# A two-direction selective scan: half of the input products moved from GpSimd to TensorE

## The chip, the cores and the metric

One Trainium2 chip, all 8 cores, f32 throughout. The metric is device time in microseconds (us) of the slowest core. The cores don't exchange data: each computes both scans of one of the two images and a quarter of that image's output rows. The engines are TensorE (PE; its weight loads PEld), VectorE (DVE), ScalarE (ACT), GpSimd (POOL) and SyncE (SP), whose queue issues most DMAs.

## The reference

```python
x1 = einsum('ij,bcj->bci', spiral_eye, x).transpose(0, 2, 1)     # (2, 4096, 256), a permutation
m1 = mamba(layernorm(x1), m1_params)                              # forward
m2 = mamba(layernorm(flip(x1)), m2_params)                        # backward
out = conv_1x1(concat(despiral(m1), despiral_r(m2)))              # permutations again

def mamba(u, ...):                       # D_IN = 512 channels, DS = 16 states, L = 4096 tokens
    x, z = split(u @ in_proj)
    x = silu(conv1d_4taps(x) + conv_b)
    dt, Bs, Cs = split(x @ x_proj)       # 16 + 16 + 16
    delta = softplus(dt @ dt_w + dt_b)
    # per channel d and state s, along the tokens t:
    #   h = h * exp(delta * A[d, s]) + (delta * x) * Bs[t, s]
    #   y = sum over s of h * Cs[t, s]
    return ((y + x * D) * silu(z)) @ out_proj
```

## The kernel before

**Tiles.** Tokens come in chunks of T = 512. A *unit* n is one chunk of one direction; there are 16, eight forward, then eight backward. A unit has 16 *steps* s, and g = 16 n + s counts steps through the run. A step treats two states (a pair) for half of the channels, that is 2 states x 2 tiles of 128 channels = 4 *blocks* of 128 channels x 512 tokens. Steps 0 to 7 are the lower half of the channels, 8 to 15 the upper.

**A step of the scan.** SP loads B and C of the pair, broadcast to 128 partitions (`load_b`, `load_c`). GpSimd writes u * B for the four blocks into a buffer of `hb` (L1270; u = delta * x is made twice a unit by `times_step`, L1208). ScalarE writes exp(delta * A) for each block into one of the four PSUM banks `da_ps` (L1133). VectorE scans (L1335), h into the bank, for the last one or two blocks into `hb`. VectorE multiplies the blocks in banks by C into `hb` (L1341), GpSimd those in `hb` (`times_c`, L1199). ScalarE saves the last column of h as the state of the next unit (`save_low`, `save_high`, L1000, L1007). TensorE turns the 128x128 pieces to token-major and adds them up over the states in `y_ps` (`sum_block`, L810, 16 transposes a step), and `skips` adds x * D (L824).

**What sets the order.** Every engine has a program written by hand, in order, with semaphores between them. TensorE sums step g-3 in its step g (LAG = 3). `hb` has RING = 5 buffers: GpSimd writes the product of step g after `summed` tells that step g-5 is summed. GpSimd's `times_c` of step g-3 stands ahead of its product of step g (C_LAG = 3). ScalarE's exponential of a block waits until the bank is free, and VectorE's scan until the exponential and the product are there. C loads go into a ring of 4, B loads into a ring of 2; SP's queue is in order too.

**The front of the next unit** runs in between. `STEPS` names the step in which TensorE makes each product and ScalarE takes it: `x0` to `x3` (in_proj, L776), `c0` to `c3` (convolution as products with diagonals, 4 taps, L786), `proj` (B, C and dt, L792), `d0` to `d3` (dt, 16 rows, L797). All go through two banks `g_ps`; `make` waits until the product before the last has been taken. ScalarE applies SiLU in step 5 (`silu_x`, L1026, with a table load before and after) and softplus in steps 8 to 14 (L1036, L1039); VectorE finishes delta (`step_sizes`, L1314).

**The permutations.** Besides, each core finds the row of each of its one-hot rows with small bf16 products (`f`, L728), gathers the rows with indirect DMAs, normalises them, and checks the one-hot matrices: ScalarE counts one piece of them in 192 of the 256 steps (`count`, L977). After the loop the last output rows are gathered, gated and projected.

## Time and profile before

| | |
|---|---|
| Time, median of 3 runs | 1908.65 us (1905.81 to 1909.76) |
| Profiled execution: its own time | 1905.59 us |
| its span, slowest core (7) | 1903.8 us |
| other cores | 1895.6 to 1903.5 us |
| granted TensorE clock, mean by core | 0.794 (core 7) to 0.834 (core 1) |
| busy: GpSimd, VectorE, ScalarE, TensorE | 1733.7, 1703.1, 1452.0, 1390.6 us |
| DMA | 463 MB, 243 GB/s in the mean |

One execution is taken by the hardware profiler on every core; a row tells of the slowest, core 7. The span goes from the first to the last instruction. Busy is the time in which an engine had at least one instruction under way. An instruction's duration holds its latency, so that the starts of two neighbours lie closer together than a duration. "Idle before" is the time in which an engine did nothing ahead of such an instruction, with what ended it. A window of 107 us covers about one unit.

### The profile page before, as it was taken

The numbers are of one execution on the slowest core, as the hardware profiler recorded it, in microseconds if no ns is written. First come the engines' busy times: TensorE is split into PE (matmuls) and PEld (weight loads), VectorE is DVE, ScalarE is ACT, GpSimd is POOL, SyncE is SP. The second block draws the span as 40 slices with busy tenths as digits, with TensorE's granted clock in tenths as the row PEclk, the third lists the DMA queues.
The fourth block names the chain that finished last, engine by engine and source line by source line (L and its number), as shares of the span: only waits on it lengthen the run. The fifth ranks groups of instructions, "written<-read, shape, count | busy, mean of one in ns | idle before, by whom it ended". The sixth has DMA issues, their size and how long they took to land.

```text
span 1903.8 us, 25032 instructions; the slowest of 8 cores (1895.6 to 1903.8 us)
## 1 busy us (share of the span) xinstructions
PE 1390.6 (73%) x7554; PEld 970.1 (51%) x7554; DVE 1703.1 (89%) x1891; ACT 1452.0 (76%) x3194; POOL 1733.7 (91%) x671
## 2 busy tenths in 40 slices
PE   1667786878868685775879776787879787776565
PEld 1224555555655564444556554555556555545444
DVE  0049999999999999989999999999999999999994
ACT  3367788777877878787887888788887888787763
POOL 0059999999999999999999999999999999999994
PEclk9868896866769697786768888877778777888798
DMA  8858888788888878878878879888888878887542
GB/s 257 288 159 267 248 265 262 224 274 267 245 255 249 268 241 255 252 237 254 250 259 241 258 245 279 255 245 255 251 252 253 258 245 258 264 252 217 179 166 83
DMA packets 149888, 463.22 MB, mean 243 GB/s; under 512 B 19920, under 2 KB 41680, under 8 KB 149744
## 3 DMA queue, kind: packets, MB, share of 16 engines
q1 hardware_dynamic: 141072, 444.59, 75.9%
q0 software_dynamic: 5120, 10.52, 1.9%
q10 hardware_dynamic: 3552, 6.42, 1.0%
q8 instruction: 62, 1.02, 0.2%
q14 instruction: 82, 0.67, 0.1%
HBM read 434.20 MB, written 27.26 MB: 242 GB/s over the span
## 4 chain that ended last, share of the span: by engine, by line
DVE 25%; issue 21%; PE 19%; POOL 13%; ACT 11%; DMA 8%; SPq 1%; DVEq 0%; ACTq 0%; POOLq 0%
DVE da_ps L1335 13%; POOL arena L1270 8%; PE g_ps L786 8%; DVE arena L1341 8%; DMA arena<-bc_scr 6%; PE y_ps L810 4%; POOL arena L1199 3%; ACT da_ps L1133 3%; DVE arena L1335 3%; PE g_ps L776 3%; DVE arena L1314 2%; PE g_ps L797 1%; PE y_ps L824 1%; DMA arena<-spiral_dram 1%; SPq L588 1%
## 5 line engine op out<-in xcount | busy, mean ns | idle before, releaser
L1270 POOL TENSOR_TENSOR arena<-arena 128x2048 f32<-128x2048 f32 x256 | 1159.4, 4529 | 13.4 <-PE y_ps L810 5.4
L1335 DVE TENSOR_TENSOR_SCAN da_ps<-da_ps,arena 128x512 f32<-128x512 f32 x708 | 879.2, 1273 | 59.9 <-ACT da_ps L1133 52.9
L1133 ACT ACTIVATE da_ps<-arena 128x512 f32<-128x512 f32 x1024 | 684.3, 684 | 17.5 <-ACT arena L915 0.5
L810 PEld LDWEIGHTS y_ps<-arena 128*128 128x128 f32 x4096 | 581.4, 167 | 137.0 <-issue 75.5
L810 PE MATMUL y_ps<-arena 128*128 128x128 f32 x4096 | 619.9, 319 | 31.4 <-POOL arena L1199 29.0
L1341 DVE TENSOR_TENSOR arena<-da_ps,arena 128x512 f32<-128x512 f32 x708 | 454.1, 671 | 1.3 <-DMA arena<-bc_scr 1.3
L1199 POOL TENSOR_TENSOR arena<-arena 128x512 f32<-128x512 f32 (+1 forms) x256 | 391.2, 1528 | 10.6 <-ACT arena L1000 6.1
L1335 DVE TENSOR_TENSOR_SCAN arena<-da_ps,arena 128x512 f32<-128x512 f32 x316 | 393.2, 1260 | 0.0
L786 PE MATMUL g_ps<-arena 128*128 128x512 f32 x512 | 256.6, 649 | 6.2 <-ACT arena L925 4.8
L1000 ACT ACTIVATE arena<-da_ps 128x2 f32<-128x2 f32 (+1 forms) x452 | 75.4, 167 | 195.3 <-DVE arena L1341 191.4
L977 ACT ACTIVATE arena<-arena 128x1024 f32<-128x1024 f32 x192 | 200.6, 1045 | 0.2 <-issue 0.2
L797 PE MATMUL g_ps<-arena 16*128 16x512 f32 x128 | 103.6, 944 | 87.8 <-ACT arena L942 79.7
L786 PEld LDWEIGHTS g_ps<-arena 128*128 128x128 f32 x512 | 100.2, 206 | 115.0 <-issue 105.6
L776 PE MATMUL g_ps<-arena 128*128 128x512 f32 x256 | 136.7, 685 | 25.8 <-ACT arena L925 21.5
L728 PE MATMUL g_ps<-arena 128*128 128x2 bf16 x1536 | 48.7, 164 | 132.3 <-issue 99.0
L1240 POOL DMA_INDIRECT arena<-x_tok_dram,rows x32 | 31.6, 987 | 104.1 <-ACT arena L906 100.5
L728 PEld LDWEIGHTS g_ps<-arena 128*128 128x128 bf16 x1536 | 46.7, 101 | 145.1 <-issue 125.5
L824 PE MATMUL y_ps<-arena 128*128 128x128 f32 x512 | 84.4, 329 | 48.2 <-ACT arena L1021 47.9
L824 PEld LDWEIGHTS y_ps<-arena 128*128 128x128 f32 x512 | 78.7, 238 | 58.6 <-issue 54.4
L1007 ACT ACTIVATE arena<-arena 128x1 f32<-128x1 f32 (+1 forms) x256 | 49.2, 192 | 72.8 <-DVE arena L1335 72.7
L776 PEld LDWEIGHTS g_ps<-arena 128*128 128x128 f32 x256 | 54.3, 224 | 88.2 <-issue 60.6
L792 PE MATMUL g_ps<-arena 128*48 128x512 f32 x128 | 82.0, 801 | 22.1 <-issue 22.1
(97 smaller groups left out, 1051.5 us busy)
## 6 DMA issues: line engine op xcount, KB each, us to landing
arena<-bc_scr SPq DMA_DIRECT2D x512, 512.0 KB, 6.6
arena<-spiral_dram SPq DMA_DIRECT2D x216, 512.0 KB, 9.2
arena<-despiral_dram SPq DMA_DIRECT2D x64, 512.0 KB, 7.4
y_scr<-arena SPq DMA_DIRECT2D x32, 512.0 KB, 9.6
xt_scr<-arena ACTq DMA_DIRECT2D x8, 512.0 KB, 8.6
xn_scr<-arena SPq DMA_DIRECT2D x32, 128.0 KB, 9.8
arena<-xt_scr SPq DMA_DIRECT2D x8, 512.0 KB, 9.2
arena<-in_proj_dram SPq DMA_DIRECT2D x2, 512.0 KB, 16.0
```

What stands on the lines that cost most here:

```text
L728: m = nc.tensor.matmul(bank[:, 0:2], high, lay.places_bf[:, b], start=(b == 0), stop=(b == NT - 1))
L776: m = nc.tensor.matmul(bank, lay.w_in[:, k, col:col + P], moving, start=(k == 0), stop=(k == KD - 1))
L786: m = nc.tensor.matmul(bank, lay.conv_diag[:, j, a], x_pre[:, j, a:a + T], start=(a == 0), stop=(a == TAPS - 1))
L797: m = nc.tensor.matmul(bank, lay.w_dt[W:W + DTR, j * P:(j + 1) * P], proj[W:W + DTR], start=True, stop=True)
L810: m = nc.tensor.matmul(sums_at(q, b % KH), hb[g % RING][:, b, q * P:(q + 1) * P], ident, is_transpose=True, start=False, stop=last, skip_g ...
L824: m = nc.tensor.matmul(sums_at(q, k), xs[n % 2][:, at, q * P:(q + 1) * P], lay.skip_diag[n // NCH][:, at], start=(k == 0 and q % 2 == 0), ...
L977: nc.scalar.activation(piece, piece, ACT.Exp, scale=-3e38, accum_out=lay.zeros[:, p.cell:p.cell + 1]).then_inc(counted, 1)
L1133: nc.scalar.activation(da_ps[:, b], delta(n, k), ACT.Exp, scale=a_neg[n // NCH][:, k, st:st + 1]).then_inc(da_ready, 1)
L1199: nc.gpsimd.tensor_tensor(h, h, c_bc[g % C_RING][:, T:].unsqueeze(1).to_broadcast([P, BLOCKS - first, T]), ALU.mult).then_inc(hc_pool, 1)
L1270: nc.gpsimd.tensor_tensor(hb[g % RING].rearrange("p (s k) t -> p s k t", s=2), both, rows_b, ALU.mult).then_inc(bu_ready, 1)
L1335: nc.vector.tensor_tensor_scan(h, da_ps[:, b], hb[g % RING][:, b], where[:, st, k:k + 1], ALU.mult, ALU.add).then_inc(scanned, 1)
L1341: nc.vector.tensor_tensor(hb[g % RING][:, b], da_ps[:, b], c_bc[g % C_RING][:, b // 2 * T:(b // 2 + 1) * T], ALU.mult).then_inc(hc_vector, 1)
```

## The change

In half of the steps (pairs 2, 3, 6 and 7 of each half: *tensor steps*) TensorE makes u * B. Twice a unit and half u is transposed (`t0` to `t3`) to token-major, `u_turned`; B is made token-major as well (`bt`, 16 products with 16 columns). For each tensor step GpSimd spreads the B of two states over half-size diagonals (`scale`, 512 elements in each partition). A product of 64 tokens of u with a 64x128 piece of these gives u * B for 64 tokens and two states; `fill` makes 4 such products a call and is called four times a step, into the banks `da_ps`, where tokens of the two states alternate. The exponentials of tensor steps go to `hb` instead, VectorE's scan reads `hb` and every second word of a bank and writes to `hb`, and GpSimd multiplies all four blocks by C. In the other steps (*bank steps*) GpSimd makes u * B as before, and VectorE multiplies all four blocks by C, in every second bank step three. Only bank steps load B. Blocks are ordered by channel tile first. C has two buffers for each kind of step. One of eight buffers for the one-hot pieces is given up. The orders of SP, TensorE, ScalarE and the steps in `STEPS` are rewritten around it, and the first normalised tiles are made somewhat later. In the diff, `load_b` and `load_c` wait by kind of step; left out are the saves (one a tensor step, `save_all`), the exponentials and the first units' lists.

```diff
-EYE_RING = 8
+EYE_RING = 7
...
+TENSOR_PAIRS = (2, 3, 6, 7)
...
+STEPS = {0: [("t0", 0), ("t1", 0), ("x0", 1), ("x1", 1)], 1: [("x2", 1), ("x3", 1)], 4: [("c0", 1), ("c1", 1)],
+         5: [("c2", 1), ("c3", 1)], 8: [("t2", 0), ("t3", 0), ("proj", 1), ("bt", 1)], 9: [("d0", 1), ("d1", 1)],
+         13: [("d2", 1), ("d3", 1)]}
...
+SOFT_AT = {10: 0, 14: 2}
+STEP_SIZES = {10: (0, 1), 14: (2, 3)}
+SUMS_AT = {11: (0, 0), 3: (-1, 1)}
...
+U_AT = {6: (1, 0), 14: (0, 1)}
...
 def vector_blocks(g):
-    n, s = divmod(g, STEPS_PER_UNIT)
-    return BLOCKS - 2 if s in pool_two(n) else BLOCKS - 1
+
+    return 0 if by_tensor(g) else BLOCKS - 1 if g % BLOCKS == 0 else BLOCKS
...
+    def product_block(g, b):
+
+        return da_ps[:, b // 2 * 2:b // 2 * 2 + 2].rearrange("p h t -> p (h t)")[:, b % 2::2]
+
+    def wait_block_free(engine, g, b):
+
+
+        if b < vector_blocks(g):
+            engine.wait_ge(hc_vector, vector_times_c(g, b))
+        else:
+            engine.wait_ge(scanned, BLOCKS * g + (b // 2 * 2 + 1 if by_tensor(g) else b) + 1)
...
+            if kind_index(g) >= KIND_RING:
+
+                was = g - PAIRS // 2
+                if vector_blocks(was):
+                    sp.wait_ge(hc_vector, vector_times_c(was, BLOCKS))
+                if vector_blocks(was) < BLOCKS:
+                    sp.wait_ge(hc_pool, pool_c_steps(was) + 1)
+            sp.dma_start(c_bc[c_slot(g)], bc_scr[n, first:first + 2].rearrange("(o s) t -> o (s t)", o=1)
+                         .to_broadcast([P, 2 * T])).then_inc(c_ld[c_slot(g)], 16)
+
+        load_b(0)
+        load_c(0)
 
         for g in range(UNITS * STEPS_PER_UNIT):
-            load_b(g)
-            if g:
-                load_c(g - 1)
+            if by_tensor(g):
+                load_c(g)
+            if g + 1 < UNITS * STEPS_PER_UNIT and not by_tensor(g + 1):
+                load_b(g + 1)
+                load_c(g + 1)
...
+            elif kind == "bt":
+
+                for q in range(TC):
+                    for k in range(KI):
+                        m = nc.tensor.matmul(bank[:, q * DS:(q + 1) * DS], xs[n % 2][:, k, q * P:(q + 1) * P], lay.w_proj[:, k, 0:DS],
+                                             start=(k == 0), stop=(k == KI - 1))
...
+        def fill(g, k, part):
+
+
+            n, s = divmod(g, STEPS_PER_UNIT)
+            at = kind_index(g)
+            if part == 0:
+                pe.wait_ge(scaled, at + 1)
+                pe.wait_ge(taken, took("t" + str(s // PAIRS * KH + k), n))
+                wait_block_free(pe, g - 1, 2 * k + 1)
+                if not by_tensor(g - 1):
+
+                    pe.wait_ge(saved, saves(g - 1) if k else saves(g - 2) + 1)
+            else:
+
+                pe.wait_ge(filled, FILLS * at + 2 * k + 1)
+            for q in range(2):
+                for h in range(2):
+                    bank = (h + part) % 2
+                    rows_of, tile, first = slice(HT * h, HT * (h + 1)), 2 * bank + q, (q * 2 + h) * 2 * HT
+                    m = nc.tensor.matmul(da_ps[:, 2 * k + bank, first:first + 2 * HT], lay.u_turned[rows_of, tile, k],
+                                         lay.b_diag[at % SCALE_RING][rows_of, tile], start=True, stop=True)
+            m.then_inc(filled, 1)
...
+                mine, following = by_tensor(g), g + 1 < UNITS * STEPS_PER_UNIT and by_tensor(g + 1)
+                if mine:
+                    fill(g, 1, 0)
+                else:
+                    make_some(todo, 2)
+                if s % PAIRS == LAG:
+                    fill(g, 1, 1)
+                    skips(n, s // PAIRS)
+                sum_late(g, 0)
+                if mine and s % PAIRS != LAG:
+                    fill(g, 1, 1)
+                sum_late(g, 1)
+                if mine:
+                    make_some(todo, 2)
+                if following:
+                    fill(g + 1, 0, 0)
+                else:
+                    make_some(todo, len(todo))
+                sum_late(g, 2)
+                if following:
+                    fill(g + 1, 0, 1)
+                sum_late(g, 3)
+                make_some(todo, len(todo))
...
+        def tensor_step(n, s, g, left):
+
+            if g >= RING:
+                act.wait_ge(summed, g - RING + 1)
+            for b in range(BLOCKS):
+                exponential(g, b)
+            if by_tensor(g - 1):
+                count_one(g)
+                if s in SUMS_AT:
+                    back, half = SUMS_AT[s]
+                    if n + back >= 0:
+                        for i in range(2):
+                            take_sums(n + back, half, i)
+                save_all(g - 1)
+            else:
+                save_low(g - 1)
+                take_all(left)
+                if s in SOFT_AT and n + 1 < UNITS:
+                    for f in (1, 2):
+                        for j in range(SOFT_AT[s], SOFT_AT[s] + 2):
+                            softplus(f, j, n + 1)
+                count_one(g)
+                if s == SILU_AT:
+                    silu(n)
+                save_high(g - 1)
+            normalise_one(g)
+            take_all(plan.step(n, s))
...
         def times_c(g):
             first = vector_blocks(g)
-            h = hb[g % RING][:, first:]
+            if first == BLOCKS:
+                return
             pool.wait_ge(saved, saves(g))
-            pool.wait_ge(c_ld[g % C_RING], 16 * (g // C_RING + 1))
-            nc.gpsimd.tensor_tensor(h, h, c_bc[g % C_RING][:, T:].unsqueeze(1).to_broadcast([P, BLOCKS - first, T]),
-                                    ALU.mult).then_inc(hc_pool, 1)
+            pool.wait_ge(c_ld[c_slot(g)], c_loads(g))
+            if first:
+                h, rows_c = hb[g % RING][:, first], c_bc[c_slot(g)][:, T:]
+            else:
+                h = hb[g % RING].rearrange("p (k s) t -> p k (s t)", k=KH)
+                rows_c = c_bc[c_slot(g)].unsqueeze(1).to_broadcast([P, KH, 2 * T])
+            nc.gpsimd.tensor_tensor(h, h, rows_c, ALU.mult).then_inc(hc_pool, 1)
...
+        def scale(g):
+
+            n, s = divmod(g, STEPS_PER_UNIT)
+            at, first = kind_index(g), 2 * TC * (s % PAIRS)
+            pool.wait_ge(taken, took("bt", n))
+            if at >= SCALE_RING:
+                pool.wait_ge(filled, FILLS * (at - SCALE_RING + 1))
+            rows_b = lay.b_tok[n % 2][:, first:first + 2 * TC].rearrange("p (s q) -> p q s", s=2).unsqueeze(2)
+            nc.gpsimd.tensor_tensor(lay.b_diag[at % SCALE_RING].rearrange("p q (t s) -> p q t s", s=2),
+                                    lay.ident_half.unsqueeze(1).unsqueeze(3).to_broadcast([P, TC, HT, 2]),
+                                    rows_b.to_broadcast([P, TC, HT, 2]), ALU.mult).then_inc(scaled, 1)
...
+                if not by_tensor(g):
+                    at = kind_index(g)
+                    pool.wait_ge(u_ready, HALVES * n + s // PAIRS + 1)
+                    pool.wait_ge(b_ld[at % B_RING], 16 * (at // B_RING + 1))
+                    if g >= RING:
+                        pool.wait_ge(summed, g - RING + 1)
+                    both = u.unsqueeze(2).to_broadcast([P, KH, 2, T])
+                    rows_b = b_bc[at % B_RING].rearrange("p (s t) -> p s t", s=2).unsqueeze(1).to_broadcast([P, KH, 2, T])
+                    nc.gpsimd.tensor_tensor(hb[g % RING].rearrange("p (k s) t -> p k s t", k=KH), both, rows_b,
+                                            ALU.mult).then_inc(bu_ready, 1)
+                if g + 2 < UNITS * STEPS_PER_UNIT and by_tensor(g + 2):
+                    scale(g + 2)
+                if s in U_AT:
+                    half, later = U_AT[s]
+                    if n + later < UNITS:
+                        times_step(n + later, half)
...
+            if by_tensor(g):
+                if b % 2 == 0:
+                    dve.wait_ge(filled, FILLS * kind_index(g) + b + 2)
+                a, bu = hb[g % RING][:, b], product_block(g, b)
+                h = a
+            else:
+                if b == 0:
+                    dve.wait_ge(bu_ready, kind_index(g) + 1)
+                a, bu = da_ps[:, b], hb[g % RING][:, b]
+                h = a if b < vector_blocks(g) else bu
+            nc.vector.tensor_tensor_scan(h, a, bu, where[:, k, st:st + 1], ALU.mult, ALU.add).then_inc(scanned, 1)
```

ScalarE's order in bank steps: in the first of two, exponentials (with `save_all` of the step before in their middle), then the products of this step are taken, then a count. In the second, `save_low`, two exponentials, `save_high`, two exponentials, a count; its products are taken in the tensor step that follows.

## Rows read from the trace of the kernel before

**Rows 1.** the page: its head and part 1, each engine's busy time in the whole span.

```profile
span 1903.8 us, 25032 instructions; the slowest of 8 cores (1895.6 to 1903.8 us)
...
PE 1390.6 (73%) x7554; PEld 970.1 (51%) x7554; DVE 1703.1 (89%) x1891; ACT 1452.0 (76%) x3194; POOL 1733.7 (91%) x671
```

**Rows 2.** busy time in two dense stretches and in one unit, core 7.

```profile
795.00:815.00 20.00, 20.00 (x94) 12.49 (x93) 20.00 (x22) 16.40 (x34) 19.65 (x8) 0.97 0.77 230
1331.00:1372.00 41.00, 40.99 (x192) 25.39 (x192) 37.78 (x41) 33.35 (x65) 40.56 (x15) 0.81 0.84 255
1277.00:1384.00 107.00, 86.49 (x434) 60.33 (x433) 103.78 (x113) 88.20 (x187) 105.69 (x40) 0.74 0.85 255
```

**Rows 3.** groups by shape: line, engine, operation, shapes, count | busy us, mean ns | idle before.

```profile
L1270 POOL TENSOR_TENSOR arena<-arena 128x2048 f32<-128x2048 f32 x256 | 1159.4, 4529 | 13.4 <-PE y_ps L810 5.4 <-issue 5.2 <-DMA arena<-bc_scr 2.5
L1335 DVE TENSOR_TENSOR_SCAN da_ps<-da_ps,arena 128x512 f32<-128x512 f32 x708 | 879.2, 1273 | 59.9 <-ACT da_ps L1133 52.9 <-POOL arena L1270 6.7 <-issue 0.3
L1133 ACT ACTIVATE da_ps<-arena 128x512 f32<-128x512 f32 x1024 | 684.3, 684 | 17.5 <-ACT arena L915 0.5 <-ACT arena L942 0.4 <-ACT arena L1000 0.2
```

**Rows 4.** who waited for whom: us in total, times, longest.

```profile
ACT arena L1000 <- DVE arena L1341: 191.4, 273, 2.5
```

**Rows 5.** the scans that end in banks: duration, first and last start.

```profile
L1335 DVE TENSOR_TENSOR_SCAN da_ps<-da_ps,arena x708: 1253/1274/1294, 125.2 to 1864.4; 128x512 f32<-128x512 f32 x177
```

**Rows 6.** timeline, all engines, within one step: start us, us, engine, line.

```profile
907.11 2.45 DVE L1335 TENSOR_TENSOR_SCAN da_ps<-da_ps,arena 128x512 f32<-128x512 f32 x2
...
909.47 1.27 DVE L1341 TENSOR_TENSOR arena<-da_ps,arena 128x512 f32<-128x512 f32 x2
...
910.66 2.45 DVE L1335 TENSOR_TENSOR_SCAN arena<-da_ps,arena 128x512 f32<-128x512 f32 x2
...
911.33 0.38 SPq L672 DMA_DIRECT2D arena<-bc_scr  x1
```

**Rows 7.** timeline of GpSimd: two successive products.

```profile
1309.96 4.52 POOL L1270 TENSOR_TENSOR arena<-arena 128x2048 f32<-128x2048 f32 x1
1314.44 1.26 POOL L1199 TENSOR_TENSOR arena<-arena 128x512 f32<-128x512 f32 x1
```

**Rows 8.** timeline of TensorE in the stretch granted 0.81.

```profile
1341.82 2.27 PE L810 MATMUL y_ps<-arena 128*128 128x128 f32 x16
1343.92 4.38 PE L786 MATMUL g_ps<-arena 128*128 128x512 f32 x8
1348.12 2.31 PE L824 MATMUL y_ps<-arena 128*128 128x128 f32 x16
1350.26 2.28 PE L810 MATMUL y_ps<-arena 128*128 128x128 f32 x16
```

**Rows 9.** timeline of TensorE in the stretch at full clock.

```profile
799.78 3.60 PE L786 MATMUL g_ps<-arena 128*128 128x512 f32 x8
803.22 1.91 PE L810 MATMUL y_ps<-arena 128*128 128x128 f32 x16
804.96 3.60 PE L786 MATMUL g_ps<-arena 128*128 128x512 f32 x8
```

**Rows 10.** timeline of weight loads, at a product of 16 rows.

```profile
1304.38 0.33 PEld L797 LDWEIGHTS g_ps<-arena 16*128 16x128 f32 x2 [0.21 <-issue]
```

**Rows 11.** transfers by source: count, KB each, median us from issue to landing.

```profile
arena<-bc_scr SPq DMA_DIRECT2D x512, 512.0 KB, 6.6
```

**Rows 12.** groups by shape: ScalarE's other work.

```profile
L977 ACT ACTIVATE arena<-arena 128x1024 f32<-128x1024 f32 x192 | 200.6, 1045 | 0.2 <-issue 0.2
...
L1036 ACT ACTIVATE arena<-arena 128x512 f32<-128x512 f32 x64 | 45.2, 709 | 0.0
...
L1000 ACT ACTIVATE arena<-da_ps 128x2 f32<-128x2 f32 x256 | 43.3, 169 | 156.6 <-DVE arena L1341 152.8 <-ACT arena L915 2.8 <-ACT arena L942 0.5
...
L1026 ACT ACTIVATE arena<-arena 128x2048 f32<-128x2048 f32 x16 | 30.6, 1915 | 0.2
...
L1026 ACT ACT_TABLE_LOAD x16 | 20.5, 1283 | 0.3
```

332 lines of the change are left out of this document (172 added, 160 removed).

## The prediction, made before the changed kernel was run

> **What bounds the kernel now.** The page comes first: the eight cores end within 8 us of each other, and VectorE and GpSimd are both near nine tenths of the span [rows 1]. Within one unit of 107 us they are busy for 103.8 and 105.7 us, TensorE for 86.5, ScalarE for 88.2 [rows 2]. Two engines share the bound, and a change has to relieve both. The groups by shape tell how little these two wait: VectorE's scans 59.9 us in all, GpSimd's products by B 13.4, of which 5.4 for TensorE [rows 3]. ScalarE waits for VectorE (191.4 us [rows 4]), so it is not a bound. TensorE has slack in half of a unit only: in the other half it runs without a gap, 40.99 of 41 us from 1331 on [rows 2].
>
> Scans begin at 125.2 us and the last starts at 1864.4 in these banks, so that VectorE is through near 1867 [rows 5]: 1742 us for 256 steps, 27.2 us for four, 108.9 a unit. Before it lie 125 us, after it 36.
>
> **Starts of successive instructions** price a step better than durations. Two scans take 2.36 us (907.11 to 909.47, 1.18 each), two VectorE products by C 1.19 (to 910.66) [rows 6]. GpSimd's 128x2048 product takes 4.48 (1309.96 to 1314.44), the 512-wide one 1.26 [rows 7].
>
> **What the work alone comes to.** Call a step whose s mod 4 is 0 or 1 a bank step, 2 or 3 a tensor step; four steps are two of each. VectorE keeps 16 scans (18.9 us) and has 7 products by C instead of about 11 (4.2 instead of 6.6), 23.1 us. GpSimd has two products by B, two four-block products by C of the same width, one single block and two `scale` of 512 elements: 4 x 4.48 + 3 x 1.26 = 21.7. With the delta instructions on the one and u and the gathers on the other both come to 95 us a unit, say 97 with their waits: 125 + 16 x 97 + 39 = 1716 us. That is what the change offers.
> Two prices have no row. The scale's broadcast costs 1.26 by width and at most 4.48, the widest row; I take 1.26, as the products by B and C are broadcasts too and go by width. A scan that reads every second word of PSUM costs 1.18, or 2.36 if each skipped word counts; I take 1.18.
> At nothing I put these: B loads fall from 256 to 128, and hardly anything waited for them; exponentials into SBUF (0.684 into PSUM [rows 3]) lie under VectorE's waits; the half identities, one eye slot less and the re-ordered prologue lie under the loading of the first 125 us, and would cost some 5 us uncovered.
>
> **What TensorE gets.** At a granted clock of 0.81 sixteen transposes take 2.10 us (1341.82 to 1343.92), one convolution product of eight records 4.20, sixteen records of the skips 2.14 [rows 8]; where 0.97 is granted, nearly the level of 2.4 GHz, the first two are 1.74 and 3.44 [rows 9]. A f32 product of 128 columns is two records of 0.131. A `fill` call is 4 such products: 1.05 us one after another, 0.52 if the two 64-row halves, which go to different banks, run side by side. These are the bounds; I take 0.52, as the calls alternate halves and banks throughout. A unit gets 32 calls (16.8 us), u turned (2.1) and `bt` (32 records, 4.2): 23 on top of 86.5, which fills TensorE as well, but the loops below are longer. Ahead of a product with fewer rows the weight loads idle 0.21 us [rows 10]; I charge 0.15 for each change of rows, between 0 and 0.21.
> The Trainium skill, "TensorEngine Tiling (Array Packing)", Key Properties, says that tiles work independently and that a change of tiling mode drains TensorE. The gap of 0.21 agrees with the second; no row of this trace shows two halves at once.
>
> **The loop that forms.** GpSimd may write the product of step g only when the sums of step g-5 are done, which TensorE makes in its step g-2 (LAG 3). For a step 4k that is now a tensor step, with the sums queued between fills that wait for VectorE. Let D2 be VectorE's start of step 2. The call `fill(2,1,0)` waits for the last product by C of step 1 and then for ScalarE's save (0.17 [rows 11]): 0.45 with the hops. Then four fills and four sums alternate: 8 x 0.52 + 7 x 0.15 = 5.2. The third of the fills needs scan (2,1), at D2 + 2.4, which is past. The sums are done at D2 + 5.7. From there GpSimd, in order, has the product by B of step 4, scale(6), the product by C of step 2, the product by B of step 5: 3 x 4.48 + 1.26 = 14.7. Step 5 starts then and takes VectorE 4 scans and 4 products by C (7.1), and step 6 begins the next turn: 5.7 + 14.7 + 7.1 + 0.1 for a semaphore = **27.6 us for four steps.**
> A second loop does not touch TensorE. After the product of step 5 GpSimd has scale(7) and the product by C of step 3 (5.7). Only then may SP load C for step 7, and the B of step 8 is queued behind that wait: two issues of 0.37 [rows 6], 6.6 to landing [rows 12], and again 14.7. With a few tenths less for overlaps: **27.7 us.**
> So VectorE, with 23.1 us of work, waits some 3.5 us before each step 4k+1, and GpSimd idles before each step 4k. A unit is 4 x 27.7 = 110.8 us against 108.9 before: the gain is spent before any engine is full.
>
> **What three of the four cycles add** (at 0.81; in brackets at full clock). Save_high of a bank step stands behind other work on ScalarE, and the second pair of banks waits for it.
> *Steps 4 to 7.* c0 and c1 are now both in step 4, c2 and c3 in step 5. Before they were one a step. From D4 - 0.9: c1 done at 7.5, sums 9.6, c3 18.0 (14.6). ScalarE copies c3 (0.6), counts (1.04 and 0.19), loads a table, does SiLU, loads a table (1.28, 1.92, 1.28) [rows 11] and saves: 24.7. Second pair of fills: 0.3 + 3 x 0.52 + 2 x 0.15 = 2.2, so scan (6,2) begins at 26.9 instead of 20.2. **+6.7 (+3.0).**
> *Steps 8 to 11.* u, proj and bt in one step keep ScalarE's copy of bt until 9.5; after a count and the first exponential step 9 starts at 12.0, not 10.2. Then the other exponentials of 9, a count, four exponentials of 10, two copies of d (1.3), four softplus (2.5 at 0.6 to 0.7 each [rows 11]), a count, the save: 23.0, fills done 25.2, wanted by 21.8. **+5.2 (+3.3).**
> *Steps 12 to 15.* Save_low at D13 + 3.6, then copies, softplus, count, save: D13 + 8.8, where VectorE is through at 7.1; 0.3 was lost anyway. **+1.4 (+1.4).**
> A count is missing in some steps: -0.4. A unit is 110.8 + 13.3 - 0.4 = 123.7, or 118.1 at full clock. Dense stretches of this core run at either (0.97 and 0.81 [rows 2]); I take the middle, **121**. At the end GpSimd's last product is four blocks wide: +3.
>
> **Sum.** 125 + 16 x 121 + 36 + 3 = 2100 us of span, against 1903.8. The profiled execution took 1905.6, its span plus 1.8, and lies 3 below the median of 1908.65, within the spread of the three runs. I forecast 2100 us, 10% slower; its own range is 2000 to 2200 (units of 115 to 127).
>
> **Rivals.**
> 1. *The loops alone.* The three delays vanish in waits that are there anyway: 125 + 16 x 110.8 + 39 = 1937. For: VectorE waits 3.5 us in each cycle. Against: the delays come after that wait, in steps 6, 10 and 14. Chance 0.14.
> 2. *The halves do not run side by side.* Each call is 1.05: four lie in the first loop (+2.1), two in each second pair, 8 to 10 us a unit: 129 to 134 us, 2230 to 2310. For: each record brings a load of 128 columns, and loads are busy 25 of 41 us in the dense stretch [rows 2]. Against: neighbouring calls use different rows and banks. A scale of 4.48 (3.2 a cycle) or a scan of 2.36 ends as high. Chance for all three 0.11.
> 3. *The other side: the loops don't close.* If the sums end early and B is there in time, GpSimd and VectorE run back to back: 97 us a unit, 1716 us, or part of the way there. The point is 27.2 us for four steps on average: the plain cycle must lose 0.5 us and the unit its 8 to 13 us of delays. For: both engines ran at 97% of a unit before, with the same kind of handing over. Against: both waits stand in the queues' order. Chance 0.11.
> 4. *No change:* loops and delays come to 27.2 by chance. 0.02.
> The forecast has 0.62.
>
> **Numbers.** The likeliest case gives 2100. The range goes from just under the loops alone, 1930, to the foot of rival 2, 2230; it leaves out rivals 3 and 4 and the upper part of rival 2, about 0.2. A measurement of this kernel tells about 0.2% from no change. Faster 0.12, same 0.02, slower 0.86.
>
> **What would show it.** VectorE idles before the scans of steps 4k+1, released by GpSimd's product by B; that product in steps 4k waits for TensorE's sums or for the load of B. GpSimd's busy time falls from 1734 to some 1560 us in a longer span, and VectorE's from 1703 to some 1560. Scans of tensor steps wait for fills, longest in steps 6 and 10. From one step 4k+1 to the next lie 27.6 us in plain cycles. Fills at 0.26 a product instead of 0.13 speak for rival 2. I am wrong if VectorE's wait per cycle is below 2 us, or if a scan or a scale with the new operands takes another time than the one taken here.

## The result, and the profile after

The changed kernel takes 2260.9 us (median of four runs, 2251.7 to 2278.5) against 1908.6 for the kernel before on the same chip: ratio 1.187, 95% interval 1.181 to 1.192. It is slower, as forecast, but by 352 us where 191 were forecast, and it lies above the range of 1930 to 2230. The profiled execution has a span of 2249.7 us, 150 more than the sum made. Some executions of every kernel fall into a slower state, in which the cores of one die show a lower clock, and times from here on are medians of the others (the expectations quote 2172 and 2094 us for runs 1 and 8, medians of all executions). (In the prediction two references are exchanged: ScalarE's group is Rows 12 and the transfers are Rows 11.)

The page after, its head and part 1, which answers to [rows 1]:

```profile
span 2249.7 us, 33915 instructions; the slowest of 8 cores (2222.4 to 2249.7 us)
...
PE 1856.2 (83%) x12418; PEld 1302.3 (58%) x12418; DVE 1571.1 (70%) x1631; ACT 1419.8 (63%) x3014; POOL 1584.9 (70%) x607
```

VectorE and GpSimd have the work that the forecast gave them (some 1560 us each). TensorE has taken their place as the fullest engine. Seven units in the middle of the run, from VectorE's start of step 1 of unit 7 to that of unit 14, first of before, then of after; the columns are the window, its length, busy time of PE, PEld, DVE, ACT, POOL, granted clock, DMA share, GB/s:

```profile
907.00:1659.00 752.00, 593.65 (x3038) 415.62 (x3037) 730.39 (x785) 616.84 (x1299) 740.96 (x272) 0.78 0.83 254
```

```profile
1071.00:1970.00 899.00, 771.01 (x5153) 542.00 (x5152) 675.28 (x672) 601.39 (x1221) 674.15 (x245) 0.86 0.56 180
```

Divided by seven: a unit was 107.4 us with 84.8 of TensorE and 104.3 of VectorE; it is now 128.4 with 110.1 of TensorE and 96.5 of VectorE. TensorE stands still for 18 us a unit and still nothing else is as full.

The groups after, which answer to [rows 3] (line, engine, operation, shapes, count | busy us, mean ns | idle before it and its releaser):

```profile
L1466 POOL TENSOR_TENSOR arena<-arena 128x2048 f32<-128x2048 f32 x128 | 580.7, 4536 | 502.5 <-PE y_ps L887 482.1
L1540 DVE TENSOR_TENSOR_SCAN da_ps<-da_ps,arena 128x512 f32<-128x512 f32 x448 | 555.0, 1278 | 347.8 <-ACT da_ps L1158 240.5
L1540 DVE TENSOR_TENSOR_SCAN arena<-arena,da_ps 128x512 f32<-128x512 f32 x512 | 622.1, 1266 | 197.8 <-PE da_ps L911 188.8
...
L911 PE MATMUL da_ps<-arena 64*128 64x128 f32 x4096 | 452.6, 349 | 217.7 <-ACT arena L1133 207.5
...
L1401 POOL TENSOR_TENSOR arena<-arena 128x512 f32<-128x512 f32 x128 | 158.2, 1236 | 0.0
```

GpSimd's product by B now waits 482 us for TensorE's sums (L887), and TensorE's fills (L911) wait 207.5 us for L1133, ScalarE's `save_banks`. The chain of work that ended last gives TensorE 47% and ScalarE 25% of the span, VectorE 5%.

Steps 5 to 8 of unit 8 show the wait of the largest miss: first the timeline of ScalarE (start us, us, engine, line), then of TensorE, VectorE and GpSimd.

```profile
1233.59 0.68 ACT L1053 ACTIVATE arena<-g_ps,arena 128x512 f32<-128x512 f32 x1
...
1235.32 1.28 ACT L1169 ACT_TABLE_LOAD   x1
1236.62 1.91 ACT L1169 ACTIVATE arena<-arena 128x2048 f32<-128x2048 f32 x1
...
1239.07 1.28 ACT L1329 ACT_TABLE_LOAD   x1
1240.36 0.17 ACT L1133 ACTIVATE arena<-da_ps 128x2 f32<-128x2 f32 x1
```

```profile
1236.07 0.66 PE L887 MATMUL y_ps<-arena 128*128 128x128 f32 x4
1240.68 1.22 PE L911 MATMUL da_ps<-arena 64*128 64x128 f32 x8 [3.95 <-ACT arena L1133]
1241.83 1.11 PE L887 MATMUL y_ps<-arena 128*128 128x128 f32 x4
1242.87 1.23 PE L911 MATMUL da_ps<-arena 64*128 64x128 f32 x8
...
1246.55 0.71 PE L911 MATMUL da_ps<-arena 64*128 64x128 f32 x8
1247.20 0.66 PE L887 MATMUL y_ps<-arena 128*128 128x128 f32 x4
1247.78 0.71 PE L911 MATMUL da_ps<-arena 64*128 64x128 f32 x8
```

```profile
1233.67 1.27 DVE L1547 TENSOR_TENSOR arena<-da_ps,arena 128x512 f32<-128x512 f32 x2
...
1244.22 2.45 DVE L1540 TENSOR_TENSOR_SCAN arena<-arena,da_ps 128x512 f32<-128x512 f32 x2 [5.48 <-PE da_ps L911]
```

```profile
1248.03 4.54 POOL L1466 TENSOR_TENSOR arena<-arena 128x2048 f32<-128x2048 f32 x1 [11.16 <-PE y_ps L887]
```

VectorE is through with step 5 at 1234.9, yet its banks are saved only at 1240.36, behind the SiLU and two table loads. The fill waits 3.95 us, the scan 5.48, and GpSimd, which needs the sums between the fills, 11.16. And the pairs of fill and sum behind the wait run at half speed: from fill to fill 2.2 us (1240.68 to 1242.87), later 1.23 (1246.55 to 1247.78). The granted clock is 0.50 in the first of these stretches and 0.94 in the second, which holds the return (columns as above):

```profile
1240.50:1245.00 4.50, 4.32 (x24) 3.32 (x24) 0.78 (x1) 3.51 (x7) 0.00 (x0) 0.50 0.94 251
1245.00:1250.00 5.00, 5.00 (x48) 3.94 (x48) 4.26 (x5) 0.21 (x1) 1.98 (x1) 0.94 1.00 339
```

These are the two levels, 1.2 and 2.4 GHz, of TensorE's clock.

### The profile page after: what moved, and what is told of

Read it like the earlier page. It is cut to its first block, busy times and chain, and to the rows that moved or that the text cites. A ratio compares the mean times of both kernels' runs of the same rounds, so it can differ in the third digit from the quotient of the medians.

```text
span 2249.7 us, 33915 instructions; the slowest of 8 cores (2222.4 to 2249.7 us)
## 1 busy us (share of the span) xinstructions
PE 1856.2 (83%) x12418; PEld 1302.3 (58%) x12418; DVE 1571.1 (70%) x1631; ACT 1419.8 (63%) x3014; POOL 1584.9 (70%) x607
## 4 chain that ended last, share of the span: by engine, by line
PE 47%; ACT 25%; issue 10%; POOL 7%; DVE 5%; DMA 4%; SPq 0%; ACTq 0%; DVEq 0%; POOLq 0%
PE da_ps L911 15%; PE y_ps L887 13%; ACT da_ps L1158 7%; PE g_ps L851 6%; ACT arena L1158 5%; ACT arena L1110 4%; PE g_ps L869 3%; PE g_ps L841 3%; POOL arena L1466 3%; POOL arena L1380 3%; DVE arena L1540 2%; PE g_ps L863 2%; PE y_ps L924 2%; DVE da_ps L1540 2%; DMA arena<-spiral_dram 2%
## 5 line engine op out<-in xcount | busy, mean ns | idle before, releaser
L1466 POOL TENSOR_TENSOR arena<-arena 128x2048 f32<-128x2048 f32 x128 | 580.7, 4536 | 502.5 <-PE y_ps L887 482.1
L1540 DVE TENSOR_TENSOR_SCAN da_ps<-da_ps,arena 128x512 f32<-128x512 f32 x448 | 555.0, 1278 | 347.8 <-ACT da_ps L1158 240.5
L1540 DVE TENSOR_TENSOR_SCAN arena<-arena,da_ps 128x512 f32<-128x512 f32 x512 | 622.1, 1266 | 197.8 <-PE da_ps L911 188.8
L887 PE MATMUL y_ps<-arena 128*128 128x128 f32 x4096 | 684.6, 311 | 10.9 <-POOL arena L1380 10.9
L1380 POOL TENSOR_TENSOR arena<-arena 128x2048 f32<-128x2048 f32 (+1 forms) x192 | 661.2, 3448 | 18.3 <-ACT arena L1152 10.5
L911 PE MATMUL da_ps<-arena 64*128 64x128 f32 x4096 | 452.6, 349 | 217.7 <-ACT arena L1133 207.5
L887 PEld LDWEIGHTS y_ps<-arena 128*128 128x128 f32 x4096 | 518.1, 158 | 151.8 <-issue 93.3
L911 PEld LDWEIGHTS da_ps<-arena 64*128 64x128 f32 x4096 | 341.3, 231 | 333.8 <-issue 325.0
L1158 ACT ACTIVATE da_ps<-arena 128x512 f32<-128x512 f32 x512 | 331.4, 679 | 23.7 <-DVE arena L1540 19.0
L1158 ACT ACTIVATE arena<-arena 128x512 f32<-128x512 f32 x512 | 326.7, 711 | 28.3 <-PE y_ps L887 25.6
L1547 DVE TENSOR_TENSOR arena<-da_ps,arena 128x512 f32<-128x512 f32 x448 | 286.5, 676 | 0.0
L1401 POOL TENSOR_TENSOR arena<-arena 128x512 f32<-128x512 f32 x128 | 158.2, 1236 | 0.0
L1021 ACT ACTIVATE arena<-g_ps,arena 128x1 f32<-128x1 f32 x48 | 12.5, 261 | 179.2 <-PE g_ps L793 178.8
L869 PE MATMUL g_ps<-arena 128*48 128x512 f32 x128 | 78.5, 771 | 38.3 <-ACT arena L1068 34.1
```

Source lines behind the costliest of these rows:

```text
L869: m = nc.tensor.matmul(bank[0:W + DTR], lay.w_proj[:, k], xs[n % 2][:, k], start=(k == 0), stop=(k == KI - 1))
L887: m = nc.tensor.matmul(sums_at(q, b // 2), hb[g % RING][:, b, q * P:(q + 1) * P], ident, is_transpose=True, start=False, stop=last, skip_g ...
L911: m = nc.tensor.matmul(da_ps[:, 2 * k + bank, first:first + 2 * HT], lay.u_turned[rows_of, tile, k], lay.b_diag[at % SCALE_RING][rows_of, ...
L1158: nc.scalar.activation(where[:, b], delta(n, k), ACT.Exp, scale=a_neg[n // NCH][:, k, st:st + 1]).then_inc(da_ready, 1)
L1380: nc.gpsimd.tensor_tensor(h, h, rows_c, ALU.mult).then_inc(hc_pool, 1)
L1401: nc.gpsimd.tensor_tensor(lay.b_diag[at % SCALE_RING].rearrange("p q (t s) -> p q t s", s=2), lay.ident_half.unsqueeze(1).unsqueeze(3).to_ ...
```

## The experiments

The theories: **A**, hand-overs (saves and sums in the engines' queues) set the time; **B**, TensorE's added work does; **C**, the loads of B and C do; **K** (formed after the fourth run), TensorE's clock falls where it waits or has little to do; **L** (formed late), the order of sums and fills closes the first loop. All times are medians, of two executions in runs 1, 3, 12, 15 and 17 and of three to six in the others; the kernel before took 1910 to 1916 us beside them. "Unit" is the mean of units 7 to 13.

**1. The late save first.**

```diff
                 take_all(left)
+                save_high(g - 1)
                 if s in SOFT_AT and n + 1 < UNITS:
...
                 if s == SILU_AT:
                     silu(n)
-                save_high(g - 1)
```

> ScalarE's save of the last two blocks of a bank step (4k+1) goes ahead of softplus, count and SiLU in the following tensor step. Theory A (the hand-overs set the time: TensorE's second pair of fills waits for this save, and the sums behind them hold GpSimd's next product by B): in step 6 the save comes when VectorE has finished step 5, 5.5 us earlier, so the stretch from step 5 to step 9 falls from 37 to 46 us by some 5, the one from step 9 to step 13 by 0.5 to 1; 16 units give 85 us less, 2175 us (2150 to 2195). Theory B (TensorE's added work sets the time): same work in the same order, at most 10 us less, 2250. Theory C (the loads of B and C, queued behind waits for GpSimd, set it): at most 10 us less too.

2156 us, 105 less than the changed kernel and within A's range; B and C had at most 10. Steps 6 to 7 fell from 11.2 to 5.7 us, a unit to 124.3. In its trace the save stands ahead of the SiLU (ScalarE), and the product by B follows 5.5 us after VectorE's start of step 6 (1307.6) instead of 11.8 (GpSimd):

```profile
1306.26 0.17 ACT L1133 ACTIVATE arena<-da_ps 128x2 f32<-128x2 f32 x1 [0.70 <-DVE arena L1547]
...
1307.48 1.28 ACT L1169 ACT_TABLE_LOAD   x1
```

```profile
1313.11 4.54 POOL L1466 TENSOR_TENSOR arena<-arena 128x2048 f32<-128x2048 f32 x1 [4.98 <-PE y_ps L887]
```

**2 and 3. GpSimd's product by B before its product by C in steps 4k+1; then the load of B before the load of C too.**

```diff
-                if g >= C_LAG:
+                if g >= C_LAG and g % BLOCKS != 1:
                     times_c(g - C_LAG)
...
                                             ALU.mult).then_inc(bu_ready, 1)
+                if g >= C_LAG and g % BLOCKS == 1:
+                    times_c(g - C_LAG)
...
 # 3 adds, on SP:
+            following = g + 1 < UNITS * STEPS_PER_UNIT and not by_tensor(g + 1)
+            if following:
+                load_b(g + 1)
             if by_tensor(g):
                 load_c(g)
-            if g + 1 < UNITS * STEPS_PER_UNIT and not by_tensor(g + 1):
-                load_b(g + 1)
+            if following:
                 load_c(g + 1)
```

> In steps 4k+1 GpSimd makes the product by B first and the product by C of step 4k-2 after it; nothing else moves. Theory A (loop sums, product by B, scale, product by C, product by B, step 4k+1): the loop loses one wide product, 4.5 us. Where late sums hold it (step 5 to 9) all of it comes back; in the other three stretches only some 2 us, until the second loop, through the load of C and the load of B queued behind it (27.7 us), holds. A unit falls by 8 to 10 us, the total to 2110 (2080 to 2150). Theory B (TensorE's volume): no change beyond 10 us. Theory C (loads set every stretch): the three short stretches stay, the long one too: 2250.

> As the kernel with GpSimd's product by B first, and the load of B for step 4k is issued ahead of the load of C for step 4k-1, so that it no longer waits for GpSimd's product by C. Theory A with both loops: the three stretches that the second loop held at 27.7 lose another 1 to 1.5 us each, 4 us a unit, 2050 us (2010 to 2090). If only the first loop counts (the load was never late): equal to the kernel with GpSimd's order alone within 10 us. Theory B: about 2250.

2240 and 2255 us: A's numbers (2110 and 2050) both missed, and B and C were nearer with some 2250. TensorE's queue of the second kernel shows why A failed: the sums of step 4k-2 wait for the product by C that was put back, and the fills of step 4k+2 stand behind these sums and wait for a save, which ScalarE gives only after four exponentials.

```profile
1283.67 1.09 PE L887 MATMUL y_ps<-arena 128*128 128x128 f32 x8 [2.14 <-POOL arena L1380]
1287.19 1.23 PE L911 MATMUL da_ps<-arena 64*128 64x128 f32 x8 [2.43 <-ACT arena L1133]
```

```profile
1284.45 2.54 ACT L1158 ACTIVATE arena<-arena 128x512 f32<-128x512 f32 x4
1286.89 0.15 ACT L1133 ACTIVATE arena<-da_ps 128x2 f32<-128x2 f32 x1
```

So a step 4k+1 that starts earlier only waits one step later. For the third there was little to win: GpSimd waits 19.3 us in all, in 5 places, for loads of B in the changed kernel. In the third GpSimd's wait for a load of B falls from 80.7 us to 55.3 and its wait for the sums rises from 384.2 to 418.7; why it is no faster than the second was not followed further.

**4. Half of each fill left out.**

```diff
-            for q in range(2):
+            for q in range(1):
```

> Every fill makes two of its four products, those of one half of the tiles; the other half of each bank keeps what was in it, so part of the product of u and B is left out. TensorE's fills take half (28 us of modelled busy time a unit become 14). Theory B (TensorE's volume sets the time): every microsecond counts, 14 us a unit, some 2035 us. Theory A (hand-overs): only the fills on the way between a save and the sums or a scan count, four in the first cycle and two in each of the others, 0.35 to 0.6 us each: 4 to 6 us a unit, 2180 (2160 to 2200). Theory C: at most 20 us.

2341 us, ratio 1.226 (1.224 to 1.229): slower than the changed kernel, with 2048 instructions less on TensorE. Every theory so far failed. A unit is 136.5 us, and TensorE is busy for 121.6 of it, *more* than with whole fills, at a granted clock of 0.71 instead of 0.86:

```profile
1085.00:2040.00 955.00, 850.95 (x4259) 595.13 (x4258) 678.60 (x672) 599.75 (x1224) 672.41 (x244) 0.71 0.60 169
```

The pairs behind a save stay at the lower level to their end, 1.77 us from fill to fill, the same 1.11 for a sum as in the slow pairs above:

```profile
1441.32 0.80 PE L911 MATMUL da_ps<-arena 64*128 64x128 f32 x4
1442.05 1.11 PE L887 MATMUL y_ps<-arena 128*128 128x128 f32 x4
1443.09 0.80 PE L911 MATMUL da_ps<-arena 64*128 64x128 f32 x4
```

**5. Both saves first** (on top of 1, `save_low(g - 1)` ahead of the tensor step's exponentials).

```diff
+            if not by_tensor(g - 1):
+                save_low(g - 1)
             for b in range(BLOCKS):
                 exponential(g, b)
...
-                save_low(g - 1)
```

> As the kernel with the late save moved ahead of softplus, count and SiLU, and ScalarE also saves the first two blocks of step 4k+1 before the four exponentials of the tensor step instead of behind them. Theory A (TensorE's first fills of step 4k+2 wait for that save): step 4k+2 starts 1.0 to 1.5 us earlier in each cycle, 5 us a unit, 80 us less than the 2172 us of the kernel with one save moved: 2095 (2070 to 2130). If products of the front (t, x, c, proj, bt) and their copies on ScalarE stand in front of step 4k+1 with a chain as long: at most 30 us less, above 2140.

2122 us, ratio 1.109 (1.106 to 1.113). That is within A's range, but only 34 below the first where A had 80, and nearer to the rival's 30 in that. Steps 1 to 2 fell from 8.6 to 7.1 us, 9 to 10 from 9.3 to 8.2; a unit is 120.2.

**6. Products that add nothing, on top of 5.**

```diff
+        def keep_busy(g, count):
+            if g >= 4:
+                for i in range(count):
+                    nc.tensor.matmul(sums_at(0, 0), ident, lay.nothing.to_broadcast([P, P]),
+                                     start=False, stop=False, skip_group_check=True)
...
             if part == 0:
+                if not by_tensor(g - 1):
+                    keep_busy(g, 8 if k else 8)
```

> As the kernel with both saves moved, and TensorE adds nothing to y_ps, with 8 products of 128 columns by a column of zeros, ahead of each of the two fills that wait for a save (step 4k+2, both pairs). Halving the fills had made the kernel slower at a granted clock of 0.75, so: theory K (TensorE falls to the 1.2 GHz level where it waits, and the chain of fills and sums behind the wait then runs at half speed): mean clock 0.90 or more against some 0.87, pairs of fill and sum at 1.23 instead of 2.2 us behind those waits, 6 to 10 us a unit less, 100 to 160 us below the kernel with both saves moved. Theory B (TensorE's volume): 8.4 us a unit of added work, 130 us above it. If the clock does not answer to it: 0 to 60 us above it, as some of the added products outlast the wait.

2222 us, 100 above run 5. The clock did rise (0.915 to 0.932 over the cores, from 0.877 to 0.896), and the time rose too, against K. B's number (130 above) is the nearest, but for 8.4 us of added work: a unit has 15 us more of TensorE's work (121.9) and is 9 longer.

**7. Each product of a fill made twice** (the loop body repeated, nothing else).

> The changed kernel, with each product of a fill made twice, so that TensorE has twice the fills (28 us of modelled busy time a unit more). Theory B (TensorE's volume): 400 us above the changed kernel, 2650. Theory A without the clock: the ten or so fills of a unit that stand between a save and the sums or a scan cost 0.65 us each at the full clock, 6 to 9 us a unit: 2360 to 2400. Theory K (the clock falls with idleness): the mean granted clock rises to 0.9 or more and gives back part or all of it: 2200 to 2330.

2473 us, ratio 1.290: between A (2360 to 2400) and B (2650), and far above K (2200 to 2330), so all three missed. TensorE has 128.9 us of work a unit, 18.8 more, and the unit is 143.5, 15 more. The clock rose only a little (0.87 to 0.89 over the cores), where K had 0.9 or more.

**8. The front spread, on top of 5**; `left` holds the products of step 4k+3.

```diff
-STEPS = {0: [("t0", 0), ("t1", 0), ("x0", 1), ("x1", 1)], 1: [("x2", 1), ("x3", 1)], 4: [("c0", 1), ("c1", 1)],
-         5: [("c2", 1), ("c3", 1)], 8: [("t2", 0), ("t3", 0), ("proj", 1), ("bt", 1)], 9: [("d0", 1), ("d1", 1)],
+STEPS = {0: [("t0", 0), ("t1", 0), ("x0", 1), ("x1", 1)], 1: [("x2", 1), ("x3", 1)], 3: [("c0", 1)], 4: [("c1", 1)],
+         5: [("c2", 1), ("c3", 1)], 7: [("proj", 1)], 8: [("t2", 0), ("t3", 0), ("bt", 1)], 9: [("d0", 1), ("d1", 1)],
...
         def first_bank_step(n, s, g, left):
...
                 exponential(g, b)
+            take_all(left)
             normalise_one(g)
```

> As the kernel with both saves moved; the front's products are spread: c0 in step 3, c1 in step 4, c2 and c3 in step 5, proj in step 7, bt in step 8, and ScalarE takes the products of a step 4k+3 behind the exponentials of step 4k+4. Theory A with the front as a third chain (the exponentials of step 4k+1 wait for the copies of the products of step 4k): step 4 to 5 falls from 10 to some 7.5 us, step 8 to 9 from 12.7 to some 9, 5 to 6 us a unit, 80 to 100 us below the kernel with both saves moved. If the chain of GpSimd's products holds step 4k+1 anyway: within 20 us of it.

2088 us, ratio 1.090 (1.086 to 1.094): 34 less than run 5, neither number. Steps 4 to 5 stayed at 10.2 us and 8 to 9 at 12.1 (12.5 in run 5), so the front's copies alone are not what held these two.

**9. Half fills and the products that add nothing** (4 and 6's edit).

> The kernel with half of each fill left out (2341 us at a granted clock of 0.75), with 8 products that add nothing ahead of each of the two fills that wait for a save. Theory K (the granted clock is what made that kernel slower than the changed one): the clock comes back to 0.85 or more, and the added work makes the kernel faster, 2180 to 2290. Theory B (TensorE's volume, clock or not): the added products cost what they did before, 100 us: 2400 to 2450.

2175 us, ratio 1.135 (1.132 to 1.139): work was added and the kernel became 166 us *faster*, at a clock of 0.90 to 0.91. The same pairs:

```profile
1381.72 0.49 PE L920 MATMUL da_ps<-arena 64*128 64x128 f32 x4
1382.14 0.66 PE L888 MATMUL y_ps<-arena 128*128 128x128 f32 x4
1382.73 0.49 PE L920 MATMUL da_ps<-arena 64*128 64x128 f32 x4
```

1.01 us from fill to fill instead of 1.77. TensorE is busy for 113.0 us a unit of 123.2. That the clock made run 4 slow is shown by this run: nothing was taken away or moved, and K's number (2180 to 2290) was missed by 5 us.

**10 and 11. On top of 8, the load of B first (3's edit); then also GpSimd's order (2's edit).**

> As the kernel with both saves moved and the front spread, where GpSimd waits 119 us in 27 places for the load of B; here the load of B for step 4k is issued ahead of the load of C for step 4k-1. Theory A (the second loop, through the two loads, now holds part of the stretches): most of the 119 us come back, 60 to 100 us less: 1995 to 2035. If TensorE's own work and its waits hold the stretches: within 20 us of the 2094 of that kernel.

> As the kernel with saves, front and loads re-ordered, and GpSimd makes the product by B of steps 4k+1 ahead of the product by C of step 4k-2. Theory A (the two loops, of which each edit alone opened only one): with the saves early the wide product is taken out of the path to step 4k+1, 2 to 3 us a cycle in two or three cycles of a unit, 60 to 120 us below the kernel with the loads re-ordered. Rival (TensorE needs the product by C for the sums that stand ahead of its fills of step 4k+2, so the product only changes its place on the path): within 20 us of it.

2080 us (ratio 1.088, 1.081 to 1.095) and 2121 us (1.107). GpSimd's waits for the load of B went from 119 to 9.1 us in run 10, those for the sums rose from 214.6 to 315.8, and the time fell by 8, which is less than the spread of either run: the second loop is there and hardly the bound. In run 11 TensorE's waits for GpSimd's product by C are back, which was that run's rival, and it loses 41 us, more than the rival's 20. First run 10, then run 11:

```profile
POOL arena L1474 <- PE y_ps L889: 315.8, 66, 10.7
...
PE y_ps L889 <- POOL arena L1388: 9.3, 4, 3.9
POOL arena L1474 <- DMA arena<-bc_scr: 9.1, 2, 5.8
```

```profile
PE y_ps L889 <- POOL arena L1388: 105.8, 55, 8.5
```

**12. One of the four products of each convolution** (three taps left out: `for a in range(1)`).

> The changed kernel with one of the four products of each convolution (c0 to c3), three of four taps left out: 10 us of dense 512-column work a unit less on TensorE. Theory B (TensorE is the bound): 10 us a unit, 160 less, 2100. Theory A (only c1 and c3 stand ahead of copies that step 5 and the SiLU need): 3 to 5 us a unit, 2180 to 2210. Theory K: the clock falls below the 0.85 of the changed kernel, and the time stays at 2220 to 2300 in spite of the work left out.

2200 us, 61 less: A's range (2180 to 2210), with the clock at 0.83, lower as K had it, but without K's time (2220 to 2300). In units 7 to 13 TensorE's work falls from 110.1 to 101.5 us a unit, the unit from 128.4 to 126.1: three quarters of the work taken away came back as waiting.

**13 and 14. TensorE's part in a quarter of the steps** (on both saves and loads first: steps 4k+3 only); in 14 GpSimd also has block 3's product by C of steps 4k+1. Softplus and SiLU go to the bank step 4k+2, and tensor steps have one buffer for C instead of two.

```diff
-TENSOR_PAIRS = (2, 3, 6, 7)
+TENSOR_PAIRS = (3, 7)
...
+STEPS = {0: [("t0", 0), ("t1", 0), ("x0", 1), ("x1", 1)], 1: [("x2", 1), ("x3", 1)], 2: [("c0", 1)], 3: [("c1", 1)], 4: [("c2", 1)],
+         5: [("c3", 1)], 7: [("proj", 1)], 8: [("t2", 0), ("t3", 0), ("bt", 1)], 9: [("d0", 1), ("d1", 1)],
...
-    return 0 if by_tensor(g) else BLOCKS - 1 if g % BLOCKS == 0 else BLOCKS
+    return 0 if by_tensor(g) else BLOCKS - 1 if g % BLOCKS in (0, 1) else BLOCKS    # 14 only
```

> With saves and loads re-ordered, TensorE makes the products of u and B in a quarter of the steps only (4k+3); step 4k+2 is a bank step again, c0 to c3 and proj stand in steps 2, 3, 4, 5 and 7, C has three buffers for bank steps and one for tensor steps. Theory A plus volume (in half of the steps TensorE's 110 us of work a unit and its waits for saves set the time): a unit has half the fills and half the hand-overs, TensorE some 98 us of work with room to wait; VectorE has 25.5 us of work in four steps and GpSimd some 21, so VectorE sets 26 to 27.5 us: units of 105 to 110, 1850 to 1930 us, level with the kernel before or faster. If one tensor step in four costs its hand-over as two do (some 4 us a cycle): units of 115 or more, 1990 and above.

> As the kernel with a quarter of the steps on TensorE, and GpSimd also makes the fourth block's product by C in steps 4k+1, so VectorE has 10 of these in four steps instead of 11. If VectorE's work sets the time: 0.6 us a cycle, 2.4 us a unit, some 35 us less. If hand-overs set it: within 10 us.

2333 and 2320 us (1.2205 and 1.2141), far above A's 1850 to 1930; the rival ("1990 and above") had no upper end. Run 14 is 13 us less, near the 10 of its second case. TensorE has 100.3 us of work in a unit of 132.7, its clock is 0.81. The waits of 13 (us, times, longest):

```profile
POOL arena L1471 <- PE y_ps L889: 621.1, 113, 15.2
...
PE da_ps L913 <- ACT arena L1135: 404.2, 73, 13.5
```

With half the fills TensorE waits twice as long for saves as in the changed kernel (404.2 us, from 207.5).

**15. Run 10 with 3 products that add nothing instead of 8.**

> The kernel with saves, front and loads re-ordered (2080 us, clock 0.89), with 3 products that add nothing ahead of each of the two fills that wait for a save, 0.8 us of work each instead of 2.1. Theory K with a cost: the clock rises to 0.90 or 0.91, the pairs behind the waits are faster by about what the added work costs: 2060 to 2100. Theory B: 6 us a unit of work, most of it on the path: 2140 to 2170.

2111 us (2102 and 2120): 31 above run 10, between K's range (2060 to 2100) and B's (2140 to 2170). The clock rose to 0.91 on six cores, as K had it, and bought less than the added work cost.

**16 to 18. The sums of step 4k-1 ahead of the fills in steps 4k+2:** alone, on run 10, and on run 14.

```diff
+                early = g % BLOCKS == 2
+                if early:
+                    for b in range(BLOCKS):
+                        sum_late(g, b)
                 if mine:
                     fill(g, 1, 0)
...
-                sum_late(g, 0)
+                if not early:
+                    sum_late(g, 0)
```

> The changed kernel with one edit on TensorE: in steps 4k+2 the four sums of step 4k-1 come ahead of the fills instead of between them. Their products by C are ready before VectorE starts step 4k+2, so these sums, for which GpSimd's product by B of step 4k+4 waits, end some 5 us earlier. Theory L (the first loop of the forecast, sums behind fills, is closed by TensorE's order): GpSimd's waits for the sums (482 us in 60 places) fall to below 150, a unit falls by 5 to 8 us, 2130 to 2180, until the saves and the front hold. Theory B or A without this loop (the saves and TensorE's volume hold the steps): within 30 us of 2261.

> The kernel with saves, front and loads re-ordered (2080 us), and the sums of steps 4k+2 ahead of the fills. Theory L: with the other chains out of the way the loop's opening is worth most of what it held, 5 to 9 us a unit: 1940 to 2000, still not below 1910, as TensorE has 105 us of work in a unit. Theory B (TensorE's volume and clock hold it at 2080): 2050 to 2100.

> The kernel with a quarter of the steps on TensorE and 10 products by C on VectorE in four steps (2320 us), and the four sums of steps 4k+2 ahead of the fills of step 4k+3. There the product by B for the next cycle waited for sums behind fills that wait for the save of the very step before: GpSimd stood still 621 us. Theory L: that wait goes, and the cycle falls from 33 to 27 or 28 us, set by VectorE's work and one hand-over: 1900 to 1980. If the save ahead of the fills and TensorE's lower clock (0.80) hold it: above 2150.

2263, 2079 and 2368 us: L fell in all three, and B's number for run 17 (2050 to 2100) was met. In run 16 GpSimd's wait for the sums is 434 us instead of 482. The expectation had overlooked that the *first* pair of fills of step 4k+2 is queued in step 4k+1, ahead of these sums, and waits for a save too. In this stretch of run 16 the wait comes at 1325.69 and the sums of step 4k-1 only behind it (the x20 are the last of step 4k-2 and all sixteen of step 4k-1):

```profile
1325.69 1.05 PE L911 MATMUL da_ps<-arena 64*128 64x128 f32 x8 [3.17 <-ACT arena L1141]
1326.67 1.11 PE L887 MATMUL y_ps<-arena 128*128 128x128 f32 x4
1327.72 1.23 PE L911 MATMUL da_ps<-arena 64*128 64x128 f32 x8
1328.87 2.60 PE L887 MATMUL y_ps<-arena 128*128 128x128 f32 x20
```

## Why the prediction was wrong, by its own steps

**Right: the prices of single operations.** The scale took 1.236 us (1.26 taken, bound 4.48), the scan from every second word of PSUM 1.266 against 1.278 for the other, the four-block product by C 4.54. A fill call of eight records took 0.65 us from its start to that of the sums behind it at the upper level (1246.55 to 1247.20), where 0.52 and 0.15 were taken. In run 9 a call of four took 0.42 (1381.72 to 1382.14), so four records more cost 0.23, or 0.06 each; one after another they take 0.11 each at this level (16 in 1.74 us [rows 9]). The two halves do run side by side. The Trainium skill, "TensorEngine Tiling (Array Packing)", Key Properties, has it so, and this agrees. Some 0.19 us are left for the change of rows. Rival 2 has nothing left. GpSimd's and VectorE's busy times came within 25 us.

**Right: the first loop's main stretch.** From GpSimd's product by B of step 4k to VectorE's start of step 4k+1, 14.7 us were forecast. In units 7 to 13, by VectorE's starts and that product's, it is 14.9, 14.8 and 14.8 in three of the four cycles (17.9 where the gathers stand in it, 1253.90 to 1256.13 in unit 8). The second loop, which made 27.6 into 27.7, hardly ever held: GpSimd waits 19.3 us in all for loads of B.

**Wrong, first: "Step 5 starts then and takes VectorE 4 scans and 4 products by C (7.1), and step 6 begins the next turn".** From step 4k+1 to 4k+2 the changed kernel takes 8.4, 8.5, 9.3 and 7.6 us, not 7.1. The fills of the first pair wait for `save_low`, which ScalarE's queue has behind a count and the four exponentials of the tensor step. The forecast knew this save, but priced it for steps 12 to 15 alone. Run 5 moves it and gains 34 us, with 7.1 in steps 1 to 2. Steps 1 to 5 took 29.7 us in the mean, not the 27.7 of the plain cycle.

**Wrong, second: "The sums are done at D2 + 5.7".** The product that waits for them starts 6.5, 6.8 and 6.8 us after step 4k+2 in three cycles, and 11.8 in steps 6 to 8. With the save moved (run 1) this last one is 5.7, just what the plain loop was given. The SiLU's delay was forecast (+6.7, or +3.0), but for VectorE's scan only: that the same late fills also hold the sums, and through them GpSimd's next 17.9 us, was left out. Steps 5 to 9 were forecast at up to 36.2 us (27.7, 6.7 and 1.8 of the next cycle) and took 38.3 in units 7 to 13 and 41.0 before that. This save is the largest single part of the miss, as run 1 gives 105 us by moving it. With both saves moved (run 5) the kernel takes 2122 us, 22 above the forecast; but the forecast held part of the save's delay in its sum, so the two don't simply add up.

**Wrong, third: TensorE's clock.** The calls were costed at a dense stretch's rate. Behind most of these waits the pairs run at 2.2 us instead of 1.23, one to three of them at a time: behind 45 of the 54 waits for a save that are over 1 us, less than 0.75 is granted in the next 2 us. Run 9 shows how much can hang on it: 166 us given back by work that adds nothing, in the kernel with half fills. In the changed kernel the share of the clock was not separated, as there the same remedy cost more than it gave. The Trainium skill, "TensorE: Matmul & The Clock Gate", "A second HAM failure mode: psum-queue depth-cycling", tells of another kernel in which short idle stretches between groups of products make the clock swing; the two levels at 1240 and 1246 us agree.

**Wrong, fourth: one unit for all.** 121 us were used throughout. Units 7 to 13 took 128.4, units 0 to 6, which also normalise and search for more rows, 136.1 (from step 1 at 118.2 us to 1070.8). The seven early ones alone are 106 us over the sum, the seven later 52; the earlier first scan (111.7 instead of 125.2 us) gives 13.5 back, and the rest lies in the last two units and the tail. About 13 us of the early 106 are this core's own: it was granted 0.69 in unit 1 and took 149.5 us for it, where six other cores were granted 0.84 to 0.87 and took 136 to 137. TensorE's projection also waits for the copy of t in step 8, once a unit (34.1 us in 15 places, up to 3.3 in units 1 to 5 and under 2 in the others); this is read from the trace, and no run tested it.

**The claim that TensorE's fullness did not matter** ("which fills TensorE as well, but the loops below are longer") was half right. The forecast of its work, 86.5 and 23, or 109.5 us, met 110.1, partly by luck: it left the changes of rows out of this sum (32 calls at 0.15 or more), and the clock was higher in these units than before (0.86, from 0.78). But added work does count: 18.8 us more a unit made it 15 longer (run 7), 15 more made it 9 longer (run 6). Work taken away does not count in the same way: 8.6 less gave 2.3 (run 12), half the fills gave a loss (run 4), and half the steps too (run 13). TensorE's fills have tied its queue to VectorE's pace: it waits for a save of the step just scanned, and what is taken out of its work turns into waiting, or into a lower clock.

**What stays open.** Saves, front and loads re-ordered come to 2080 us, 167 above the kernel before, with TensorE busy for 104.8 of 116.0 us a unit. How much of this is its work and how much the lock-step was not separated; run 13, meant for it, changed the lock-step, the buffers of C and ScalarE's order too. Why steps 4 to 5 and 8 to 9 stayed at 10 and 12 us with the front spread is open. A sixth buffer for the products, which would take the sums out of GpSimd's path, was not tried. No version here beats the kernel before.

## What to carry to other kernels

When work goes to an engine that used to run behind the others, ask what its queue now waits for: a product that writes where another engine has just read ties the whole queue, with the sums of older steps in it, to the newest step. Cost each small save by its place in its engine's queue and for everyone behind it, in every cycle and not only where something large stands ahead. And cost TensorE's work behind a wait at the lower clock level.
